# Two streams' expert rounds: interleaved unit by unit, or one stream's round after the other's

## The edit

The 2 rounds x 2 streams x 8 units become one list of 32 turns: round 0 of stream 0, round 0 of stream 1, round 1 of stream 0, round 1 of stream 1. Every engine goes through the list one stream's unit at a time; on PE a turn is the gate product of this turn, the up product of the next, the down product of the one before. A stream's turned tokens, router, routing, closing sum and norm stand among the units of the other stream. The next pair's stream 0 has its turning and its key, value and receptance products among the last eight units; the closing norm of stream 1 stands in the next pair's slots. Identity products in these places go from 12, 16, 80 and (in the slot behind) 22 to 0, 0, 8 and 4. The sigmoid of that first slot is taken as a tanh of half the argument, with the one added and the half multiplied in existing VectorE operations.

```diff
+TURNS = ROUNDS * STREAMS * UNITS
+def turn(q):
+    return q // (STREAMS * UNITS), q // UNITS % STREAMS, q % UNITS
...
@@ tensor
-                            keep_turning(time_mix[0], 3, 22)
+                            keep_turning(time_mix[0], 3 if time_mix[1] else 0, 22 if time_mix[1] else 4)
...
-                    for j in range(ROUNDS):
...
-                            for u in range(UNITS): ...   (weights, gate(u + 1), both streams down(u), up(u + 2))
-                        if j < ROUNDS - 1:
-                            keep_turning(1, 1, 16)
...
+                    turned_tokens(0, 0)
+                    up(0)
+                    router(0, 0)
+                    heads_joined(1)
+                    for q in range(TURNS):
+                        j, s, u = turn(q)
+                        gate(q)
+                        if q < TURNS - 1:
+                            up(q + 1)
+                        if q:
+                            down(q - 1)
+                        if u == SHARED - 1:
+                            turned_weights(s, j)
+                        if u >= SHARED:
+                            weights(q)
+                        if q < TURNS - UNITS:
+                            later, other = j + s, 1 - s
+                            if u == 4:
+                                turned_tokens(other, later)
+                            if u == 5:
+                                router(other, later)
+                        elif p < PAIRS - 1:
+                            if u == 1:
                                 turned_rows(p + 1, 0, 0)
+                            if u == 3:
+                                key(p + 1, 0, 0)
+                                value(p + 1, 0, 0)
+                                receptance(p + 1, 0, 0)
+                    down(TURNS - 1)
                     if p < PAIRS - 1:
-                        key(p + 1, 0, 0)
-                        value(p + 1, 0, 0)
-                        receptance(p + 1, 0, 0)
-                        keep_turning(0, 0, 80)
+                        keep_turning(0, 0, 8)
                         time_mixed(p + 1, 0, 0)
@@ scalar
+                        if p and (s, l) == (0, 0):
+                            nc.scalar.activation(sr[s][:, :], ps[s][:, 3, :], ACT.Tanh, scale=0.5).then_inc(
+                                sig["sr"][s], 1)
...
+                    turned_out(0, 0)
+                    up_out(0)
+                    for q in range(TURNS):
+                        j, s, u = turn(q)
+                        silu(q)
+                        if q < TURNS - 1:
+                            up_out(q + 1)
+                        if q == 0:
+                            weights_raised(0, 0)
+                        if u == SHARED - 1:
+                            weights_out(s, j)
+                        if q < TURNS - UNITS:
+                            if u == 4:
+                                turned_out(other, later)
+                            if u == 7:
+                                weights_raised(other, later)
+                        elif p < PAIRS - 1:
+                            if u == 1:
+                                normed_h(p + 1, 0, 0, 1)
+                            if u == 3:
+                                key_and_receptance(p + 1, 0, 0)
@@ vector
+                    for q in range(TURNS):
+                        unit_out(q)
+                        if u == 0:
+                            weighed(s, j)
+                        if phase and u == 1:
+                            round_added(other, phase // 3)
+                        if phase and u == 2:
+                            round_normed(other, phase // 3)
+                        if u == 6 and later < ROUNDS:
+                            routed(other, later)
...
+                        if phase == 3:
+                            if u == 3:
+                                rounds_joined(0, p)
+                            if u == 4:
+                                arguments(p + 1, 0, 0)
+                            if u == 5:
+                                rows_out(0, p)
                     if p < PAIRS - 1:
                         n_cv = numerators(p + 1, 0, 0)
                         gated(p + 1, 0, 0, n_cv)
+                    round_added(1, 1)
+                    round_normed(1, 1)
+                    if p < PAIRS - 1:
                         dve.wait_ge(sig["xn"][0], past("xn", p + 1))
                         rows_added(p + 1, 0, 0)
+                    else:
+                        rounds_joined(1, p)
+                        rows_out(1, p)
```

More of the change, by code:

```diff
@@ L410, in root @@
                             sig["rstd"][s], 1)
-                    for s in order:
+                    seen[:] = [1 if p else 0, 0]
+                    for s in order[1 if p else 0:]:
                         root(s)
-                    for n in range(norms - seen[0]):
+                    for s in both:
+                        root(s)
+                    if p < PAIRS - 1:
                         for s in both:
[L417 to L421, removed]
+                            ahead_root(pool, s, past("next_var", p) + 1)
+                    root(0)
+                    if p < PAIRS - 1:
+                        for s in both:
+                            ahead_root(pool, s, past("next_var", p) + 2)
+                    root(1)
+                    root(0)
+                    root(0)
+                    root(1)
+                    if p < PAIRS - 1:
+                        root(0)
+                    root(1)
             @block.tensor
@@ new lines, in gate, with router @@
+                    def gate(q):
+                        j, s, u = turn(q)
+                        n = UNITS * j + u
+                        pe.wait_ge(sig["h_out"][s], past("h_out", p) + n + 1)
+                        if n:
+                            pe.wait_ge(sig["silu"][s], past("silu", p) + n)
+                        product(s, WE[:, UNITS + u, :], h_e[s][u % 2], 1).then_inc(sig["g_ready"][s], 1)
+                    def router(s, j):
+                        pe.wait_ge(sig["h"][s], past("h", p) + 2 * LAYERS + 2 + j)
+                        for b in range(ROWS):
+                            last = nc.tensor.matmul(ps[s][:, 2, b * EXPERTS:(b + 1) * EXPERTS],
+                                                    xT[s][:, b * P:(b + 1) * P],
+                                                    WROUT[:, j * EXPERTS:(j + 1) * EXPERTS],
+                                                    start=b == 0, stop=True, skip_group_check=True)
+                        last.then_inc(sig["gate"][s], 1)
@@ new lines, in turned_weights, with weights @@
+                    def turned_weights(s, j):
+                        pe.wait_ge(sig["w_split"][s], past("w_split", p) + j + 1)
+                        for b in range(ROWS):
+                            last = nc.tensor.transpose(ps[s][0:WROWS, 2, b * P:(b + 1) * P], wts[s][:, b, :], IDENT)
+                        last.then_inc(sig["wT"][s], 1)
+                    def weights(q):
+                        j, s, u = turn(q)
+                        if u == SHARED:
+                            pe.wait_ge(sig["wT_out"][s], past("wT_out", p) + j + 1)
+                        else:
+                            pe.wait_ge(sig["t_out"][s], past("t_out", p) + UNITS * j + u)
+                        product(s, WSEL[:, u - SHARED:u - SHARED + 1].broadcast_to([WROWS, P]), wT[s][:, :],
+                                2).then_inc(sig["wb"][s], 1)
@@ new lines, in down @@
+                    def down(q):
+                        j, s, u = turn(q)
+                        pe.wait_ge(sig["t_out"][s], past("t_out", p) + UNITS * j + u + 1)
+                        token_major(s, t_e[s][u % 2], WE[:, 2 * UNITS + u, :], 3, u == 0, False).then_inc(
+                            sig["z_part"][s], 1)
+                        if u < UNITS - 1:
+                            return
+                        for b in range(ROWS):
+                            last = nc.tensor.matmul(ps[s][:, 3, b * P:(b + 1) * P],
+                                                    wT[s][:, b * P:(b + 1) * P].bitcast(F32), BDOWN[:, :],
+                                                    start=False, stop=True, skip_group_check=True)
+                        last.then_inc(sig["z_done"][s], 1)
@@ new lines, in turned_out, with up_out @@
+                    def turned_out(s, j):
+                        act.wait_ge(sig["xT"][s], past("xT", p) + 2 * LAYERS + 2 + j)
+                        nc.scalar.activation(xT[s][:, :], ps[s][:, 0, :], ACT.Identity).then_inc(sig["h"][s], 1)
+                    def up_out(q):
+                        j, s, u = turn(q)
+                        n = UNITS * j + u
+                        at = VEC_SBUP + u if u < SHARED else VEC_BUP + u - SHARED
+                        act.wait_ge(sig["up"][s], past("up", p) + n + 1)
+                        if n > 1:
```

(145 more changed lines are left out.)

253 lines of the change are left out of this document (63 added, 190 removed).

## The computation

```python
for j in range(C):                                   # C = 2 rounds
    residual = xf
    gate = (xf @ router_W[j] + router_b[j]) / TEMP
    _, ids = jax.lax.top_k(gate + gate_bias[j], TOPK)
    sel = (ids[:, :, None] == jnp.arange(E)[None, None, :]).any(axis=1)
    weights = jax.nn.softmax(jnp.where(sel, gate, -jnp.inf), axis=-1)
    h = jnp.einsum('nh,ehi->eni', xf, exp_Wup) + exp_bup[:, None, :]
    h = jax.nn.silu(jnp.einsum('eni,eij->enj', h, exp_Wg) + exp_bg[:, None, :]) * h
    eo = jnp.einsum('eni,eih->enh', h, exp_Wdown) + exp_bdown[:, None, :]
    combined = jnp.einsum('ne,enh->nh', weights, eo)
    ...                                              # two shared units, same form, unweighted
    y = residual + combined + share_out
    y = y * jax.lax.rsqrt(jnp.mean(y * y, axis=-1, keepdims=True) + EPS) * norm_w[j]
    xf = y
```

## Where the time went without the edit

| what | us |
|---|---|
| time, median of three runs | 1625.05 |
| profiled execution, own time | 1631.79 |
| its span on the core | 1630.0 |
| TensorE (PE) busy | 1446.5 (89%) |
| of it, identity with identity (L449), 2352 products | 286.2 |
| VectorE (DVE) busy | 1054.0 (65%) |
| ScalarE (ACT) busy | 768.7 (47%) |
| mean granted clock of TensorE, share of full | 0.971 |
| routing of one stream on VectorE (L1122 to L1150), first one | 303.05 to 306.30 |
| load of a ScalarE function table, each | 1.28 |

### One profiled run, no edit

The page is one execution under the profiler, slowest core; times in us unless marked ns, Lnnn a source line. Parts: engine busy times, 40 slices in busy tenths (PEclk is TensorE's granted clock), DMA queues, the critical chain, the costliest instruction groups (busy, mean ns, idle before and its releaser), DMA issues.

```text
span 1630.0 us, 26615 instructions
## 1 busy us (share of the span) xinstructions
PE 1446.5 (89%) x10864; PEld 1041.0 (64%) x10864; DVE 1054.0 (65%) x2813; ACT 768.7 (47%) x1166; POOL 130.3 (8%) x136
## 2 busy tenths in 40 slices
PE   1999988899999997899999999789999999878995
PEld 0766666665866775656587766565668667556553
DVE  3777764565777784456577877455667777645455
ACT  2565553525265554353435565435344555534442
POOL 3000000010100000000010000000011000000001
PEclk9999999989999998998999999999899999989998
DMA  4000000000000000000000000000000000000000
GB/s 165 1 1 0 1 27 2 1 1 1 27 1 1 1 7 21 3 1 1 1 27 1 1 1 7 21 2 0 1 1 27 1 1 1 13 2 2 1 1 13
DMA packets 13685, 15.76 MB, mean 10 GB/s; under 512 B 2158, under 2 KB 10748, under 8 KB 13436
## 3 DMA queue, kind: packets, MB, share of 16 engines
q1 hardware_dynamic: 12508, 8.82, 1.9%
q10 hardware_dynamic: 1056, 5.24, 0.9%
HBM read 11.97 MB, written 2.10 MB: 9 GB/s over the span
## 4 chain that ended last, share of the span: by engine, by line
PE 52%; DVE 30%; ACT 11%; issue 2%; POOL 2%; DVEq 0%; POOLq 0%
PE ps L438 16%; PE ps L433 11%; PE ps L449 7%; DVE stats L934 4%; DVE xn L954 4%; PE ps L443 4%; ACT kf L857 3%; PE ps L444 3%; ACT L778 2%; DVE sa L1036 2%; DVE sbb L1025 2%; PE ps L543 2%; PE ps L428 2%; POOL rstd L409 2%; PE ps L554 2%
## 5 line engine op out<-in xcount | busy, mean ns | idle before, releaser
L449 PE MATMUL ps<-CONST 128*128 128x128 f32 x2352 | 286.2, 281 | 0.0
L449 PEld LDWEIGHTS ps<-CONST 128*128 128x128 f32 x2352 | 280.4, 198 | 3.5 <-issue 3.4
L409 POOL TENSOR_TENSOR rstd<-veps,HALF 128x4 f32<-128x4 f32 x96 | 101.2, 1054 | 1255.6 <-DVE veps L946 1007.5
L745 ACT ACTIVATE hp<-ps,VECS 128x512 f32<-128x512 f32 x64 | 49.3, 777 | 269.6 <-PE ps L428 269.6
L438 PE MATMUL ps<-mr,WE 128*128 128x512 f32 x256 | 123.5, 602 | 6.2 <-ACT mr L882 6.2
L986 DVE TENSOR_REDUCE smax<-ps 128x16 f32<-128x2048 f32 x32 | 73.3, 2291 | 82.1 <-PE ps L520 82.1
L438 PE MATMUL ps<-mk,W 128*128 128x512 f32 x256 | 121.7, 620 | 4.6 <-DVE mk L969 4.6
L433 PE MATMUL ps<-W,kf 128*128 128x128 f32 x1024 | 125.2, 275 | 0.0
L433 PEld LDWEIGHTS ps<-W,kf 128*128 128x128 f32 x1024 | 119.5, 192 | 3.0 <-issue 3.0
L954 DVE TENSOR_SCALAR xn<-x,mvar,rstd 128x128 f32<-128x128 f32 x320 | 86.7, 343 | 40.3 <-POOL rstd L409 39.5
L443 PE MATMUL ps<-hp,W 128*128 128x512 f32 x192 | 102.8, 617 | 2.6 <-ACT hp L745 2.6
(11 more groups left out here) (169 smaller groups left out, 2547.8 us busy)
## 6 DMA issues: line engine op xcount, KB each, us to landing
W<-wl ACTq DMA_DIRECT2D x4, 832.0 KB, 5.5
x<-xs SPq DMA_DIRECT2D x8, 256.0 KB, 3.5
ctxs<-ctxT SPq DMA_DIRECT2D x8, 256.0 KB, 3.1
kf<-bias_rows SPq DMA_DIRECT2D x8, 256.0 KB, 2.8
out<-xn SPq DMA_DIRECT2D x8, 256.0 KB, 2.4
WE<-we ACTq DMA_DIRECT2D x1, 1536.0 KB, 9.2
ROWB<-rows SPq DMA_DIRECT2D x1, 268.0 KB, 5.5
kf<-wx ACTq DMA_DIRECT2D x1, 192.0 KB, 7.6
```

What stands on the lines that cost most here:

```text
L409: nc.gpsimd.tensor_tensor(rstd[s][:, :], veps[s][:, :], HALF[:, :], ALU.pow).then_inc(sig["rstd"][s], 1)
L449: nc.tensor.matmul(ps[s][:, bank, 0:P], IDENT, IDENT, start=True, stop=True)
```

## Timing with the edit

Faster: a run takes 3.4% less time than it did.

| | before | after |
|---|---|---|
| time, median, us | 1625.62 (4 runs) | 1567.92 (4 runs, 1567.41 to 1579.37) |
| ratio to before, 95% interval | 1 | 0.9655 (0.9635 to 0.9674) |
| profiled execution, own time / span, us | 1631.79 / 1630.0 | 1567.41 / 1565.6 |
| mean granted clock | 0.971 | 0.974 |

The account below looks back on a forecast made before the run. TensorE was taken to set the pace mid-round, and waiting to cost about 42 us of 153.8 at the borders. 144 us instead saves 10 us for each of three pairs, plus 9 for the last: 39 less, 1586 us, range 1560 to 1614.

Parts of the forecast that it names:

- 10 for each of three pairs: Expert stage and first slot behind it: 144 us against 153.8, so 10 us less for each of three pairs.
- The last pair, 9 us: Last pair, with no slot behind its expert stage: given 9 us less.
- A turn at 3.04 us, 97.3 us for 32 turns: Middle of a round: TensorE sets the pace at 3.04 us for one stream's unit, 97.3 us for 32 turns.
- Ten us of stalls and pipeline start: Pipeline start, and stalls where routing (3.25 us) or two table loads (2.56 us) stand in a turn: 10 us a pair.
- the forecast had 112: TensorE's work in expert stage and first slot: 97.3 us of turns plus about 15 us of other products, left unchanged.
- 122 had been forecast to the last unit: Expert stage to its last unit: the 112 us of TensorE work plus 10 us of pipeline start and stalls.
- A tail of 16.5 us: After the last unit: numerators, gated, stream 1's sum and norm, rows added and root, 16.5 us from the operations' durations.
- Half clock in the slot behind, 4 us: Slot behind the tail: clock at half because TensorE is idle for most of the tail, 4 us.
- stream 1's closing norm there, 1.5 us: Next pair's slot: stream 1's closing norm, moved there, takes 1.5 us.
- waiting that is filled: Round borders and first slot: about 42 us of waiting in 153.8, most of it filled with the other stream's units.
- The way to a slower kernel that the forecast named: Turns bound by the ScalarE and VectorE loop: at 3.6 us a turn 128 turns cost 72 us, 1658 us; slower 0.08.

## Review

### Why the prediction was right in its direction, and too cautious by 19 us

**What the cause is.** At the start and the end of every expert round the kernel before had both streams waiting together in one chain of sum, statistics, root, norm, turning, router and routing, and at the end of the pair the closing norms and the next mixer slot as well. The change puts one stream's chain among the other stream's units, where TensorE has 3 us of its own work a unit. The number that shows it: with a single such border opened again in the kernel after, and nothing added or removed, the kernel took 1623.8 us, ratio 0.9986 to the kernel before, so 54 of the 56 us that the change had gained by ratio were lost. With TensorE kept at work in the waits the same open border took 1602.1 us, so 34 of the 54 us are the bare chain (8.4 a pair) and 20 came with the clock, 17 of them at half clock in the stage itself. Such parts don't add up to the gain: the kernel after pays about 6 us a pair for slower turns, so with one border open it can be as slow as the kernel before, although its other borders are closed. The others were not opened.

**It was not the identity products.** They are 94 us less in the kernel after. Removing them alone from the kernel before made it 1633.5 us, 0.3% slower. **Nor was it the clock by itself:** holding it between the rounds of the kernel before saved 3 us a pair there, lost them in the next cross attention, and gave 1627.8 us, no change. The kernels before and after both have 20.5 us of half clock in each of the first two pairs.

The forecast was 39 us: 10 for each of three pairs and 9 for the last. Term by term:

- *The last pair, 9 us.* Measured 9.3, from the division before the stage to the end.
- *A turn at 3.04 us, 97.3 us for 32 turns.* This step was wrong by 6 us: a turn takes 3.23 us, 103.4 for 32. Side by side, two products of a kind follow each other; in turns, TensorE goes to another kind after each. By the rows, the gate product came 0.97 us before the up product and the eight down products took 0.99; before, two gate products took 1.82 and two sets of down products 1.79. The weight product took 0.42 a stream instead of 0.33.
- *Ten us of stalls and pipeline start.* Too much by 7. In the first pair's stage of the kernel after TensorE waits 3.0 us in all, 2.1 of them at its start; the last unit ends 120.8 us after the stage's start, so TensorE's own work is about 118 us, where the forecast had 112. Routing on VectorE (3.24 us, 355.59 to 358.83) and the two table loads on ScalarE stand in the slack of a turn and held TensorE for 0.20 us, at each of the four routings. The two errors, 6 us too little and 7 too much, cancelled by luck: 122 had been forecast to the last unit.
- *A tail of 16.5 us.* Measured 15.7.
- *Half clock in the slot behind, 4 us, and stream 1's closing norm there, 1.5 us.* This is the term that was off with nothing to set against it. Half clock did come (0.50 from 431.8 to 438.6 us), but the slot, from its first products to its norms, took 22.9 us instead of 21.4: both together cost 1.5 us, not 5.5. The slot's first products take 1.91 and 1.50 us instead of 1.02, and by the third the clock is back; filling the idle time there brought the key's copy forward by 1.7 us.
- *Left out altogether:* stream 0's turned tokens now stand ahead of stream 1's joined heads on TensorE. From stream 1's division to the turning it was 1.8 us and is 0.4: 1.4 us a pair.

So 10 + 2 (stage and tail) + 4 (clock and norm) + 1.4 = 17.4 us a pair, against 17.1 measured. Three times 17.1 and 9.3 are 60.6 us; the medians differ by 57.7. Of the three between them 1.4 lie ahead of the first expert stage, whose division comes at 291.4 us instead of 290.0; the rest is within the spread of the runs (1567.4 to 1579.4 us for the kernel after).

**Where the gain shows.** The forecast spoke of waiting that is filled, and its sum put the last unit at 122 us and the tail behind it at 16.5. That is how it came: both kernels end their last unit 121 us after the stage's start, since the overlap at the borders paid for slower turns and for the slot's work inside the stage, and what is visible is a tail of 15.7 us in place of 32.8. Of that the slot's products and arguments account for 4 us a pair (behind the units again, they made the kernel 1583.6 us); the rest is closings that no longer stand there. How much each closing is worth was not tried.

**The way to a slower kernel that the forecast named** was a turn bound by the loop through ScalarE and VectorE, at 3.6 us. It didn't happen: none of the turn's TensorE rows waits. From the end of the gate product to the end of the second VectorE product it is 2.97 us (369.79 to 372.76), and the down products that need it start 3.93 us behind the gate product. But 0.83 of the 2.97 us is VectorE waiting for the weight product, which stands last in TensorE's turn; the silu and the two products with their starts are the other 2.14. By that estimate the loop had about 1.8 us to spare, and it fits that a routing of 3.24 us and two table loads in one turn held TensorE for no more than 0.20.

### What to carry to other kernels

Where two streams run in lockstep, look for the places where both wait for the same kind of chain; giving each stream a whole round in turn hides one's chain under the other's work, as long as the loop of a single stream is shorter than the TensorE work that stands between its gate and its down products (here 2.1 us in 3.9). Price an open wait with what the clock does behind it: here a border of 8.4 us a pair cost 13.5 in the total. Identity products that fill such waits are worth their place until the waits themselves are gone, so remove them with the waits and not before.

### What the runs showed of the hardware that had not been expected

- TensorE's granted clock fell from 1.00 to 0.50, 2.4 to 1.2 GHz, behind short waits between stretches of full work: behind one of 1.27 us in the kernel before it stood there for 10.2 us (355.3 to 365.5) although TensorE was busy through most of them, and behind one of 0.85 us in the kernel after (418.55 to 419.40) for 3.4 us (421.5 to 425.0). At the open border, with a wait of 0.85 us and one of 3.72, it stood for 17.1 us. The Trainium skill, page "TensorE: Matmul & The Clock Gate", section "What's actually happening", says that a clock gate passes half or all of the pulses by how busy the engine has been recently; the two levels agree with these rows.
- Clock given back in one place did not always shorten the kernel: held between the rounds it saved 3.0 us there, and the next cross attention took 3.0 us more, with the clock at half for 17.1 us in place of 6.8. The place where the clock falls had moved; the 20.5 us of half clock in each of the first two pairs stayed.
- A table load on ScalarE took 1.28 us in the kernel after, and with the start of the next function 1.29 (305.17 to 306.46). The Trainium skill, page "ScalarE: Activation LUTs", section "What ACT_TABLE_LOAD costs", gives about 2.66 us for a switch, of which 1.38 a drain. No such drain shows here: the ACTIVATE ahead of the load ended at 305.15 and the load began at 305.17.
- The first slot's tanh ran behind a copy with no table load in front (405.83), where its sigmoid had taken one of 1.28 us (425.57, before).
